# Moving the attention's output bias from VectorE to GpSimd

### Which function is being tuned?

```python
x = x + 0.5 * _L0_ffn_ref(_layernorm(x), ...)
x = x + _L0_attn_ref(_layernorm(x), W_qkv, b_qkv, W_o, b_o)
x = x + 0.5 * _L0_ffn_ref(_layernorm(x), ...)
...
def _L0_attn_ref(x, W_qkv, b_qkv, W_o, b_o):
    qkv = x @ W_qkv.T + b_qkv
    ...
    scores = jnp.einsum('bhqd,bhkd->bhqk', Q, K) / np.sqrt(D_HEAD)
    attn = jax.nn.softmax(scores + causal, axis=-1)
    O = jnp.einsum('bhqk,bhkd->bhqd', attn, V)
    O = O.transpose(0, 2, 1, 3).reshape(b, t, d)
    return O @ W_o.T + b_o
```

### What does the change do?

VectorE's bias add and the wait that links it to the statistics go. GpSimd adds the same bias to the batch's tiles of X behind the mask of head 6, one step earlier, when the batch has been normalised; VectorE's residual waits for that by a new semaphore. The order of the two additions changes, and with it only the rounding.

```diff
@@ at_dve
-            loaded(v, "neg_qlo", "neg_klo", "bo0")
+            loaded(v, "neg_qlo", "neg_klo")
...
             def residual(b):
                 v.wait_ge(S("at_y"), b + 1)
+                v.wait_ge(S("at_xb"), b + 1)
                 xb = X[:, bass.ds(b * BATCH_T, BATCH_T), :]
                 v.tensor_tensor(xb, PS[:, 7, SEQ:2 * SEQ].rearrange("p (k d) -> p k d", d=P), xb, ALU.add).then_inc(S("at_xy"), 1)
 
-            def bias_stats(b):
-                xb = X[:, bass.ds(b * BATCH_T, BATCH_T), :]
+            def new_stats(b):
                 v.wait_ge(S("at_xy"), b + 2)
-                link(v, v.tensor_tensor(xb, xb, plain["bo0"][:, :].unsqueeze(1).broadcast_to([P, BATCH_T, P]), ALU.add))
                 tile_stats(v, b * BATCH_T, BATCH_T).then_inc(S("at_stats"), 1)
...
         def at_pool(g, s):
+            loaded(g, "bo0")
...
                     g.affine_select(diag, diag, pattern=[[0, 2], [0, 2], [1, P]], compare_op=ALU.is_ge, fill=0.0, base=0,
                                     channel_multiplier=-1).then_inc(S("at_causal"), 1)
+                    if h == 6:
+                        xb = X[:, b * BATCH_T:(b + 1) * BATCH_T, :]
+                        g.wait_ge(S("at_xn"), b + 1)
+                        g.tensor_tensor(xb, xb, plain["bo0"][:, :].unsqueeze(1).broadcast_to([P, BATCH_T, P]), ALU.add)\
+                         .then_inc(S("at_xb"), 1)
```

More of the change, by code:

```diff
@@ L1853, in step @@
                     if ending and h == 5:
-                        bias_stats(b - 2)
+                        new_stats(b - 2)
                     if b + 1 in PREP_AT and h in (5, 6):
@@ L1881, in finish @@
                 residual(b - 1)
-                bias_stats(b - 1)
+                new_stats(b - 1)
                 prep_norm(v, 3, 1)
@@ L1889, in finish @@
                 residual(b)
-                bias_stats(b)
+                new_stats(b)
             at_steps(v, first, step, finish)
```

### Where does the old version spend its time?

How to read it: one execution, slowest core, us unless ns; L and a number is a source line. 1 busy time by engine, 2 the same in 40 slices (tenths; PEclk the granted TensorE clock), 3 DMA queues, 4 the chain that set the end, 5 groups by cost and what they waited for, 6 DMA issues and landing times.

```text
span 1357.7 us, 27345 instructions
## 1 busy us (share of the span) xinstructions
PE 1155.9 (85%) x9416; PEld 703.5 (52%) x9416; DVE 1020.8 (75%) x2523; ACT 688.9 (51%) x1191; POOL 731.2 (54%) x809
## 2 busy tenths in 40 slices
PE   1078796789998889879797899999999999999998
PEld 1066674456665555467674344455544555444443
DVE  6566474887887878556355988888898887888875
ACT  3143343355554545433233556655666656666665
POOL 5827454233334237436546666656666565666665
PEclk9999896898998889779798999999999999999999
DMA  9242417000000000201304444443424444455553
GB/s 250 78 91 78 141 58 132 9 2 1 2 1 2 1 2 25 56 9 41 112 29 109 121 102 100 124 111 96 111 70 120 111 109 110 122 135 135 134 136 83
DMA packets 89711, 110.59 MB, mean 81 GB/s; under 512 B 10206, under 2 KB 52960, under 8 KB 88940
## 3 DMA queue, kind: packets, MB, share of 16 engines
q1 hardware_dynamic: 84460, 98.32, 29.7%
q0 software_dynamic: 5120, 10.53, 2.4%
HBM read 88.81 MB, written 20.00 MB: 80 GB/s over the span
## 4 chain that ended last, share of the span: by engine, by line
PE 46%; DVE 26%; POOL 10%; ACT 8%; issue 8%; DMA 2%; SPq 0%; POOLq 0%; DVEq 0%; ACTq 0%
POOL sorted_x L583 4%; POOL R L1210 3%; DVE PS L1302 3%; DVE R L1295 3%; DVE R L1774 2%; DVE xn L396 2%; PE PS L973 2%; PE PS L975 2%; DVE R L1782 2%; PE PS L974 2%; PE PS L965 2%; PE PS L964 2%; PE PS L963 2%; PE PS L955 2%; PE PS L953 2%
## 5 line engine op out<-in xcount | busy, mean ns | idle before, releaser
L1129 ACT ACTIVATE R<-PS 128x512 f16<-128x512 f32 x256 | 152.4, 595 | 180.5 <-DVE PS L1302 177.2
L1210 POOL TENSOR_TENSOR R<-R,stage_b 128x512 f32<-128x512 f32 x128 | 162.3, 1274 | 115.4 <-ACT R L1122 73.7
L1210 POOL TENSOR_TENSOR R<-R,V 128x512 f32<-128x512 f32 x128 | 163.4, 1279 | 109.5 <-ACT R L1122 99.2
L1302 DVE SCALAR_TENSOR_TENSOR PS<-PS,R 128x512 f32<-128x512 f32 x256 | 177.6, 694 | 56.5 <-POOL R L1210 52.1
L1122 ACT ACTIVATE R<-PS 128x512 f32<-128x512 f32 x256 | 152.5, 596 | 52.6 <-PE PS L955 44.5
L1295 DVE TENSOR_TENSOR R<-PS,R 128x512 f16<-128x512 f32 x256 | 173.7, 679 | 0.1
L603 POOL DMA_INDIRECT tokens_y<-R,target x96 | 101.7, 1059 | 103.9 <-ACT R L809 90.0
L1905 POOL TENSOR_TENSOR carrier<-minus_half 128x1 f32<-128x1 f32 x128 | 25.1, 196 | 217.5 <-ACT R L1698 217.2
L1698 ACT ACTIVATE R<-PS 128x768 f32<-128x768 f32 x128 | 103.5, 809 | 57.6 <-PE PS L1562 55.9
L973 PE MATMUL PS<-R,wd_hi 128*128 128x512 f16 x256 | 97.4, 381 | 25.4 <-ACT R L1133 13.2
L802 ACT ACTIVATE R<-PS 128x512 f32<-128x512 f32 x96 | 57.3, 597 | 95.3 <-PE PS L715 87.8
(11 more groups left out here) (286 smaller groups left out, 3219.6 us busy)
## 6 DMA issues: line engine op xcount, KB each, us to landing
stage_b<-route_w SPq DMA_DIRECT2D x128, 256.0 KB, 4.1
V<-route_w SPq DMA_DIRECT2D x128, 256.0 KB, 4.7
sorted_x<-zeros SPq DMA_DIRECT2D x24, 258.0 KB, 9.0
R<-sorted_x SPq DMA_DIRECT2D x12, 516.0 KB, 5.3
R<-in_w SPq DMA_DIRECT2D x2, 2048.0 KB, 8.9
R<-tokens_y SPq DMA_DIRECT2D x6, 512.0 KB, 5.0
out<-X SPq DMA_DIRECT2D x8, 256.0 KB, 2.3
X<-in_x SPq DMA_DIRECT2D x3, 512.0 KB, 9.6
```

The source lines that it names most:

```text
L1129: act.activation(h_hi[:, k % H_BUF, :], PS[:, 2 + k % 4, :], ACT.Copy).then_inc(S("f1_hi"), 1)
L1210: g.tensor_tensor(t1[:, k % 2, :], gate[:, k % 2, :], wb[slot // 2][:, slot % 2, k % 2, :], ALU.mult)\
L1302: v.scalar_tensor_tensor(PS[:, 2 + k % 4, :], PS[:, 2 + k % 4, :], INV_A, t1[:, k % 2, :], ALU.mult, ALU.mult)\
```

### How long did it take before?

| what | us |
|---|---|
| time, median of 3 runs (1353.21 to 1354.27) | 1353.63 |
| time of the profiled execution | 1359.5 |
| its span in the profile | 1357.7 |
| busy in the span: PE / DVE / ACT / POOL | 1155.9 / 1020.8 / 688.9 / 731.2 |
| stretch 320 to 360 us, busy of 40: PE / DVE / ACT / POOL | 37.05 / 33.01 / 22.76 / 13.59 |

### Did it help?

The kernel now needs 2.2% more time.

The kernel with the change took 1382.26 us (median of 4 runs, 1381.47 to 1385.51) against 1353.48 us (also 4 runs): a ratio of 1.0216, with a 95% interval from 1.0203 to 1.0228. It is 28.8 us slower by the medians.

The account below looks back on a forecast made before the run. VectorE and TensorE were taken to share the attention's limit, the loop following VectorE. Of at most 5.9 us saved, holds under GpSimd's masks left about 1 us: 1352.4 us, range 1347.4 to 1356.6.

Parts of the forecast that it names:

- The step that named the mechanism: Attention: VectorE's SBUF-to-SBUF operations wait while GpSimd works; a key copy under a mask took 0.85 us, 0.43 us longer.
- The step that failed first: Steady attention batches: normalisation, moved 0.37 us earlier, is held by head 6's mask; most gain given back, about 1 us left.
- The prediction's bad case: GpSimd's add precedes the waiting normalisation: VectorE stands 0.65 us more, 0.37 us saved; 4 us over 14 batches, 1357.5 us.
- the gain itself: Attention, VectorE's bias add removed: at most 0.37 us per batch, 5.9 us over 16 batches, which would be 1347.7 us.
- What was priced rightly: GpSimd's 128x256 add behind head 6's mask: 0.65 us; head 7's mask some 0.2 us later, mostly ahead of the mix.

### Why was the prediction wrong?

The forecast was no change within noise, 1352.4 us, with up to 1356.6 us; the kernel became 28.8 us slower, 1382.26 us.

**The main cause.** GpSimd's bias add, put behind the mask of head 6, runs while VectorE's two normalisations are due, and they wait until GpSimd's operations are over. The pair took 1.61 us instead of 0.59 us, and the negated maxima that follow, now later, were held by the next mask as well. At full clock a batch then took 20.02 us instead of 18.66 us, and TensorE, which waited longer in each batch, lost its full clock in every other one. With the same add one head earlier the pair took 0.60 us and the kernel 1361.0 us; with the add left where it was and the pair moved ahead of it, where VectorE had stood idle for 0.84 us, the kernel took 1353.7 us. Both ways of parting the two remove 21.3 us or more of the loss.

**The step that named the mechanism held, though not as widely as it was put.** The prediction read from one key copy of 0.85 us under a mask that VectorE's operations from SBUF to SBUF wait for GpSimd. The normalisations and the negated maxima did wait, to the end of a GpSimd instruction, and so did the key copy (0.89 us) where the normalisations were moved ahead of the add. But the statistics, which also go from SBUF to SBUF, did not: none of the 192 took over 0.30 us in either kernel, and three that began one after another under a mask of the kernel before (at 270.16 us) took 0.27 to 0.28 us. And the key copy, which the prediction expected to be held too, took 0.41 us in a steady batch of the changed kernel, as it came only behind the mask of head 7. The Trainium skill, page "SBUF — State Buffer", section "Who interferes with whom", has a rule: VectorE and GpSimd share a pair of ports, taken by whoever starts first for the whole instruction, and `tensor_scalar` and `copy` in their two-port modes compete for it while `tensor_reduce` does not. The trace agrees on which operations are held: normalisation, negated maxima and key copy were, and maxima that read PSUM kept their 0.42 and 0.68 us under masks. On who goes first, the measurement decides: by its recorded start the first normalisation came ahead of the add (336.27 against 336.34 us), while the mask of head 6 still ran, and yet the add went first.

**The step that failed first: what holds the normalisation, and how long.** The prediction expected the mask of head 6 to hold it "to about the same moment" as before, so that most of the gain would be given back and nothing lost. That hold did not appear: with the bias left out on every engine, so that no add was in the way, the pair took 0.59 us. The prediction's bad case had the add go first, as it did, but priced it at 0.65 us for the pair and 1357.5 us in all, which lies above its own range. GpSimd had three operations back to back, and VectorE two that were held. The first waited for the add and the second for the mask behind it: 1.02 us more in the pair. The later negated maxima then fell under the mask of head 0, for which the prediction had nothing: another 0.46 us (0.66 us instead of 0.20 us).

**The second: TensorE's clock, a term that the prediction left out.** It counted VectorE's time one for one. At full clock that is nearly so: VectorE's busy time grew by 1.15 us a batch, from 15.46 us to 16.61 us, and the batch by 1.36 us, from 18.66 us to 20.02 us. But TensorE then stood not busy for 2.8 us of a batch instead of 1.5 us, and its granted clock fell in every other steady batch from 2.4 to 1.2 GHz for a part of it. Two batches of the changed kernel in a row (us from and to, length, busy time of PE, PEld, DVE, ACT, POOL, then granted clock, DMA share, GB/s):

```profile
336.27:356.29 20.02, 17.25 (x218) 11.34 (x216) 16.61 (x36) 10.71 (x18) 6.85 (x18) 1.00 0.01 2
356.29:380.61 24.32, 21.66 (x218) 15.07 (x216) 16.68 (x36) 10.95 (x18) 6.86 (x18) 0.79 0.01 1
```

One of the kernel before:

```profile
342.36:361.02 18.66, 17.20 (x217) 11.35 (x216) 15.46 (x37) 10.61 (x18) 6.21 (x16) 1.00 0.01 2
```

The second batch has the same work on every engine and takes 4.3 us more, all of it in TensorE's busy time. The nine batches in a row in which pair and maxima were both held took 204.2 us, and the same nine 176.1 us in the near-median trace of the kernel before (spans 1379.8 and 1349.6 us): 28.1 us of the 30.2 us between the two executions. Nine times 1.36 us is 12.2 us; the other 16 us are by this estimate the clock's. That a later VectorE is enough to bring the clock down was shown by giving VectorE in the kernel before 1.0 us of further maxima a batch, with GpSimd's work as it was: with a hold of the negated maxima under a mask that was there before, this became 1.5 us, and the kernel took 1392.3 us, with the clock at 0.79 to 0.92 in three batches in a row.

**The third: the gain itself.** The prediction allowed 0.37 us a batch, 5.9 us in all, and took TensorE's wait of 0.49 us for the maxima as room for it. With the bias left out on every engine a steady batch took 18.54 us, only 0.12 us less: VectorE then waits 0.24 us for TensorE ahead of the query add. And that kernel was not faster but 6.8 us slower, 1360.5 us. In two late batches its clock was 0.81 where a trace of the kernel before had 0.92 to 0.93, and those two took 8.0 us longer; why the clock is lower there stays open. These 8 us are no part of the 28.8 us, since in its trace the changed kernel's own two batches there took 45.9 us, as long as the 46.0 us of before.

**What was priced rightly.** GpSimd's add took 0.72 us (0.65 us was estimated), and the later mask of head 7 did no harm to the mix: where the add stayed and only the normalisations moved, the loss was gone.

### What carries over to other kernels?

Before work goes from VectorE to GpSimd, look in the trace for VectorE operations that take longer under a GpSimd instruction than elsewhere (here normalisations, negated maxima and key copies, but not statistics or reads of PSUM), and put GpSimd's work where none of them is due: one head earlier was worth 21.3 us here. Count the hold once for each VectorE operation and not once for the added one, since back-to-back GpSimd operations can each take a turn. And where TensorE runs a loop at its full clock, price a delay by the batches that may lose the clock (4.3 us each here) as well as by its own length. Even leaving out work on VectorE went with a lower clock elsewhere, 8.0 us in two batches.

### What did the runs show that was not expected?

Two VectorE operations in a row were held by two GpSimd operations in a row: 0.88 us for the first and 1.61 us for the pair, where GpSimd's second full operation began only 0.11 us after the add ended. A held VectorE operation shows no later start in the trace but a longer duration, 0.34 us becoming 0.88 us.

A kernel with less work on VectorE and no more anywhere was slower, 1360.5 against 1353.6 us, and by the traces the difference lies in TensorE's clock in two batches.
